# Norm and route in two halves at the three places where a norm stands alone

## The chip, the cores and the metric

One core of one Trainium2 chip. The metric is the device time of one execution, in microseconds (us); lower is better. Engines: TensorE (PE; its weight loads are listed as PEld), VectorE (DVE), ScalarE (ACT), GpSimd (POOL) and SyncE (SP), and 16 DMA engines that all queues share.

## The reference, cut to what matters

```python
def layernorm(x): return (x - mean(x)) / sqrt(var(x) + 1e-5)        # over the 128 features
def top1(x):   # 8 experts, each token goes to one
    e = argmax(softmax(x @ router_w.T))
    return square(relu(x @ expert_fc[e])) @ expert_proj[e].T
def top4(x):   # 32 experts, each token goes to four, and one shared expert for all tokens
    w, e = top_k(softmax(x @ router_w.T + bias), 4); w = w / sum(w)
    return sum_k w[k] * expert(e[k], x) + shared(x)
x = x + 0.5 * top1(layernorm(x))      # x: 16 x 256 tokens of 128 features
x = x + attention0(layernorm(x))
x = x + 0.5 * top1(layernorm(x))
x = x + 0.5 * top4(layernorm(x))
x = x + attention1(layernorm(x))
x = x + 0.5 * top4(layernorm(x))
```

## The kernel before, in words

The 4096 tokens lie on chip as 32 tiles of 128 (X), in 8 groups of 4 tiles. The six steps of the reference are six phases, `moe0, attn0, moe0, moe1, attn1, moe1`; each engine has its own instruction list, written out phase by phase (the functions `run` at the end of `build`), and the engines meet at semaphores alone. Within an engine the order is the order written.

A norm has two forms. Behind a MoE phase it is woven into that phase's end. In the first phase and behind either attention it **stands alone**, and these three places (the first `moe0` at the start, the second `moe0` behind `attn0`, the last `moe1` behind `attn1`) are what the change touches. There, VectorE works out the scales of all 32 tiles (`ln_scales`, L380 to L401). For each group it then centres four tiles into XN (`ln_center`, L407), TensorE transposes them (`ln_transpose`, L417), ScalarE copies the transposed rows to fp16 (`ln_half`, L423), VectorE takes the rest (`ln_rest`, L429), and TensorE multiplies by the router's weights (`ln_logits`, three matmuls for each tile, recorded at L298 to L300). VectorE's list has the centring of a group ahead of the rest of the group before it, so that its wait for ScalarE is covered; only at the first and the last group is it not.

Routing goes by two parts: part 0 is tiles 0 to 15 (groups 0 to 3), part 1 the others. `route_part` is a chain of small VectorE steps, each of which waits for the one before it; two TensorE steps come in between (`route_tensor`, L480 to L486). L578 ends the list of slots of a part (ROW), L581 its table of blocks. Before the change all 8 groups are normed, then part 0 is routed, then part 1.

What waits for the routes: POOL's `dispatch_pool` waits for ROW of a part (L623) and sends each tile of XN by one indirect DMA (L624) to its slots in memory: 16 for a part in `moe0`, 64 in `moe1`, part 0 first; POOL has nothing else to do there. SP's `blocks_sync` waits for all steps of both routes (L756) and for part 0's indirect DMAs to land (L757), then loads the first blocks of slots (L768). TensorE's `blocks_tensor` waits for all weight splits, both tables and a loaded block, and begins with transposes (L805). In the first phase the weights are split into two fp16 halves on ScalarE (L348) and VectorE (L353), on VectorE behind both routes; SP waits for the last split (L318) ahead of its first block load. In `moe1` TensorE does half of the shared expert (`shared_tensor`, L649 to L667; ScalarE's part is L710) between the routes and the blocks; it waits for both tables (L645).

Lines that the working touches: L407, L417, L423, L429 (norm), L513 or L509 (first step of a route), L578 (last step), L353 (splits), L624 (dispatch), L768 and L805 (first block), L710 (shared expert), L1042 (first activation of a block), L1097 (POOL's gather of results, an indirect DMA too).

Of the kernel before, what the change touches and what calls it, by code (L numbers as in the profile page):

```python
# [60 lines left out]
L0 = Moe("top1", E=8, K=1, J=2, H=512, parts=2)  # L61
# [40 lines left out]
def wait(eng, signal, n):  # L102

    if not is_static(n) or n > 0:
        eng.wait_ge(*signal.at(n))


def build(nc, a, out, phases=None):
    phases = phases or PHASES
    ctx = ExitStack()  # L110
    with ctx:
# [21 lines left out]
        IDF = sb("IDF", [P, P], F32)  # L133
        TRI = sb("TRI", [P, P], F16)
# [113 lines left out]
        def banks(b, n=1):  # L248
            return PS[:, b:b + n, :].rearrange("p b c -> p (b c)")
# [38 lines left out]
        splits = []  # L288
# [137 lines left out]
        def ln_rest(dve, g, at=0):  # L426

            dve.wait_ge(*ln_hi.at(g + 1))
            nc.vector.tensor_tensor(XT[:, g * 2 * GC + GC:(g + 1) * 2 * GC], banks(at + g % 2),  # L429
                                    XT[:, g * 2 * GC:g * 2 * GC + GC], ALU.subtract).then_inc(ln_xt.sem, 1)  # L430

        def ln_logits(pe, L, g):

            pe.wait_ge(*ln_xt.at(g + 1))
            for j in range(GT):
                x = [XT[:, g * 2 * GC + h * GC + j * P:g * 2 * GC + h * GC + (j + 1) * P] for h in range(2)]
                at = (g * GT + j) % L.tiles * L.E
                ins = product3(banks(2 + g * GT // L.tiles)[:, at:at + L.E], x,
                               [w[:, :] for w in RW[L.tag]])
            ins.then_inc(logits.sem, 1)  # L440

        def ln_vector(dve, first, link):
            if first:
                with dve.Fori(0, NG) as g:
                    for j in range(GT):
                        statistics(g * GT + j)
            dve.wait_ge(*consts.at(CONSTS))
            dve.wait_ge(*ln_stat.at(NT))
            ln_scales(link, 0, NT)
            for g in range(NG):  # L450
                ln_center(dve, g)
                if g > 0:
                    ln_rest(dve, g - 1)
            ln_rest(dve, NG - 1)

        def ln_scalar(act):
            for g in range(NG):
                ln_half(act, g)

        def ln_tensor(pe, L):  # L460

            if L:
                pe.wait_ge(*w_lo.at(FIRST if L is L0 else len(splits)))
            for g in range(NG):
                ln_transpose(pe, g)
                if L and g > 0:
                    ln_logits(pe, L, g - 1)
            if L:
                ln_logits(pe, L, NG - 1)

        LN_COUNTS = {ln_stat: NT, ln_norm: NG, ln_hi: NG, ln_tr: NG, ln_xt: NG}


        def route_tensor(pe, L):
            for q in range(L.parts):

                pe.wait_ge(*rt_choice.at(q + 1))
                wait(pe, rt_row, q)
                n = L.ET
                nc.tensor.matmul(banks(4)[:, :n], TRI[:, :], MH[:, :n], start=True, stop=True)  # L480
                nc.tensor.matmul(banks(6)[:, :n], ONES[:, :], MH[:, :n], start=True, stop=True
                                 ).then_inc(rt_pos.sem, 1)

                pe.wait_ge(*rt_bex.at(q + 1))
                wait(pe, rt_tab, q)
                nc.tensor.transpose(banks(5)[0:1, 0:P], BEX[:, :], IDF[:, :]).then_inc(rt_brow.sem, 1)  # L486

        def route_vector(dve, L):
            link = Chain(dve, rt_step)
            if L is L1:  # L490
                dve.wait_ge(*bias_loaded.at(16))
            for q in range(L.parts):
                dve.wait_ge(*logits.at((q + 1) * NG // L.parts))
                route_part(dve, L, q, link)
            assert link.n == route_steps(L)

        def route_part(dve, L, q, link):
            E, K, ET, TQ = L.E, L.K, L.ET, L.tiles
# [99 lines left out]
        def route_steps(L):  # L598

            return L.parts * (5 + (0 if L.K == 1 else 2) + 3 + 5 + 2 + 2 + 2 + 2 * L.K + 5 + (7 if L is L1 else 0))  # L600

        def route_scalar(act, L):
            if L is L1:
                ex = EX[:, :L.ET]
                for q in range(L.parts):
                    for n, v in enumerate((ex, W4[:, q * L.tiles:(q + 1) * L.tiles, :])):
                        act.wait_ge(*rt_shift.at(2 * q + n + 1))
                        nc.scalar.activation(v, v, ACT.Exp).then_inc(rt_exp.sem, 1)

        def carry_wait():  # L610

# [1463 lines left out]
        @block.scalar  # L2075
        def _(act):
            split_scalar(act, 0, FIRST)

            def run(ph, ready, n, nxt):
                if ready:  # L2080
                    for s, c in ready:
                        act.wait_ge(s, c)
                    ln_scalar(act)
                k = n + 1 if nxt else None
                if ph in ("moe0", "moe1"):
                    L = L0 if ph == "moe0" else L1
                    route_scalar(act, L)
                if n == 0:
                    split_scalar(act, FIRST, len(splits))
                if ph in ("moe0", "moe1"):  # L2090
                    if L is L1:
                        act.wait_ge(*rt_row.at(L.parts))
                        shared_scalar(act, 0)
                    if L is L1:
                        top4_scalar(act)
                    else:
                        blocks_scalar(act, L)
                    if L is L1:
                        shared_scalar(act, 1, k)
                    else:  # L2100
                        combine_scalar(act, k, nxt)
                if ph == "attn0":
                    attn0_scalar(act)
                if ph == "attn1":
                    attn1_scalar(act)
            each_phase(run)

        @block.vector
        def _(dve):
            nc.vector.memset(ZERO[:, :], 0.0).then_inc(zeros.sem, 1)  # L2110
            split_vector(dve, 0, FIRST)
            norm_link = Chain(dve, ln_step)

            def run(ph, ready, n, nxt):
                if ready:
                    for s, c in ready:
                        dve.wait_ge(s, c)
                    ln_vector(dve, n == 0, norm_link)
                k = n + 1 if nxt else None
                if ph in ("moe0", "moe1"):  # L2120
                    L = L0 if ph == "moe0" else L1
                    route_vector(dve, L)
                if n == 0:
# [12 lines left out]
        @block.tensor  # L2136
        def _(pe):
            for L in (L0, L1):
                L.regs = [[pe.alloc_register(f"{L.tag}_expert{u}_{j}") for j in range(L.J)] for u in range(4)]

            def run(ph, ready, n, nxt):
                layers = {"moe0": L0, "moe1": L1}
                if ready:
                    pe.wait_ge(*consts.at(CONSTS))
                    for s, c in ready:
                        pe.wait_ge(s, c)
                    ln_tensor(pe, layers.get(ph))
                k = n + 1 if nxt else None
                if ph in ("moe0", "moe1"):
                    L = L0 if ph == "moe0" else L1  # L2150
                    route_tensor(pe, L)
                    if L is L1:
                        shared_tensor(pe, 0)
                    if L is L1:
                        top4_tensor(pe)
                    else:
                        blocks_tensor(pe, L)
                    if L is L1:
                        shared_tensor(pe, 1, k)
                    else:  # L2160
                        combine_tensor(pe, k, layers.get(nxt), nxt)
                if ph == "attn0":
                    attn0_tensor(pe)
                if ph == "attn1":
                    attn1_tensor(pe)
            each_phase(run)


# [75 lines left out]
```

## Time and profile before

| what | value |
|---|---|
| runs before, median of 3 (lowest, highest) | 2298.1 us (2295.47, 2302.91) |
| the profiled execution, its own time | 2293.12 us |
| its span, first to last instruction | 2291.3 us |
| mean granted TensorE clock | 0.719 of full speed |
| busy: PE, PEld | 1262.1 us (55%), 918.9 us (40%) |
| busy: DVE, POOL, ACT | 1128.9 us (49%), 969.6 us (42%), 782.2 us (34%) |
| POOL's indirect DMAs, dispatch L624 and gather L1097 | 320 and 320 issues |

Rows of a timeline have the start in us from the span's first instruction, the busy time in us, the engine, the line, the operation, what it writes and reads, how many were merged (x), and in brackets the idle time of that engine just before, with what ended it. "remote" there means a release that the profile can't name. No engine is busy all the time; the phases follow one another, so a time is gained where a phase's first work comes earlier.

### The profile page before, as it was taken

The numbers are of one execution on the slowest core, as the hardware profiler recorded it, in microseconds if no ns is written. First come the engines' busy times: TensorE is split into PE (matmuls) and PEld (weight loads), VectorE is DVE, ScalarE is ACT, GpSimd is POOL, SyncE is SP. The second block draws the span as 40 slices with busy tenths as digits, with TensorE's granted clock in tenths as the row PEclk, the third lists the DMA queues.
The fourth block names the chain that finished last, engine by engine and source line by source line (L and its number), as shares of the span: only waits on it lengthen the run. The fifth ranks groups of instructions, "written<-read, shape, count | busy, mean of one in ns | idle before, by whom it ended". The sixth has DMA issues, their size and how long they took to land.

```text
span 2291.3 us, 34404 instructions
## 1 busy us (share of the span) xinstructions
PE 1262.1 (55%) x11513; PEld 918.9 (40%) x11545; DVE 1128.9 (49%) x2864; ACT 782.2 (34%) x1164; POOL 969.6 (42%) x1052
## 2 busy tenths in 40 slices
PE   2594687628613119937513487777732106937733
PEld 1484466528601007836401144444421004937511
DVE  6445576653584003314405699889877002413413
ACT  1242466504300004413201188888820002513300
POOL 0523254441317750043470166666616770052372
PEclk9997799859856559978756655555556658978966
DMA  7221244012201212423110000000001211424211
GB/s 288 83 78 63 83 146 154 15 42 74 63 12 50 70 41 96 146 86 121 63 53 6 10 2 2 3 3 2 2 1 39 70 53 59 148 82 129 88 52 53
DMA packets 100014, 150.60 MB, mean 66 GB/s; under 512 B 21408, under 2 KB 54816, under 8 KB 99104
## 3 DMA queue, kind: packets, MB, share of 16 engines
q1 hardware_dynamic: 58656, 75.30, 10.0%
q0 software_dynamic: 20480, 41.98, 5.9%
q10 hardware_dynamic: 20736, 31.47, 4.1%
q8 instruction: 84, 1.38, 0.3%
q14 instruction: 58, 0.48, 0.1%
HBM read 74.16 MB, written 74.45 MB: 65 GB/s over the span
## 4 chain that ended last, share of the span: by engine, by line
PE 33%; another core or an unknown queue 24%; DVE 18%; issue 14%; ACT 3%; SPq 3%; DMA 2%; POOL 1%; ACTq 0%; DVEq 0%; POOLq 0%
PE PS L908 7%; PE PS L930 3%; PE PS L845 2%; PE PS L298 2%; PE PS L300 2%; SPq L1308 2%; PE PS L299 2%; PE PS L916 2%; PE PS L1752 2%; PE PS L893 2%; DVE AREA L1918 1%; DVE X L1117 1%; PE PS L658 1%; PE PS L1768 1%
## 5 line engine op out<-in xcount | busy, mean ns | idle before, releaser
L1097 POOL DMA_INDIRECT AREA<-results_top,ROW x320 | 304.0, 950 | 625.1 <-DMA results_top<-AREA 411.8
L624 POOL DMA_INDIRECT slots_top<-XN,ROW x320 | 318.9, 997 | 292.6 <-DVE ROW L578 186.5
L740 DVE SCALAR_TENSOR_TENSOR AREA<-PS,AREA 128x512 f32<-128x512 f32 x64 | 43.8, 690 | 439.6 <-issue 255.0
L710 ACT ACTIVATE AREA<-PS 128x512 f32<-128x512 f32 x64 | 37.9, 597 | 480.5 <-remote 383.6
L1713 POOL TENSOR_TENSOR AREA<-AREA 128x1024 f16<-128x1024 f32 x64 | 151.4, 2366 | 91.9 <-ACT AREA L1853 91.7
L908 PE MATMUL PS<-WGU,AREA 128*128 x768 | 188.2, 389 | 2.3 <-ACT AREA L972 2.3
L1009 DVE SCALAR_TENSOR_TENSOR AREA<-PS,AREA 128x512 f32<-128x512 f32 x96 | 66.4, 692 | 247.9 <-ACT AREA L983 185.2
L930 PE MATMUL PS<-WD,AREA 128*128 x768 | 109.6, 289 | 107.8 <-DVE AREA L1004 101.3
L1942 DVE TENSOR_REDUCE AREA<-PS 128x4 f32<-128x1024 f32 x128 | 156.0, 1219 | 25.3 <-PE PS L1740 24.5
L1846 ACT ACTIVATE AREA<-PS,AREA 128x1024 f32<-128x1024 f32 x128 | 142.6, 1114 | 53.2 <-PE PS L1752 53.2
L930 PEld LDWEIGHTS PS<-WD,AREA 128*128 128x128 f32 x768 | 105.6, 202 | 117.6 <-DVE AREA L1004 45.6
L908 PEld LDWEIGHTS PS<-WGU,AREA 128*128 128x128 f32 x768 | 143.1, 197 | 19.6 <-ACT AREA L972 3.2
L1341 POOL TENSOR_TENSOR AREA<-AREA 128x1536 f16<-128x1536 f32 x32 | 92.9, 2904 | 101.2 <-ACT AREA L1556 101.2
L1853 ACT ACTIVATE AREA<-AREA 128x1024 f16<-128x1024 f32 x128 | 135.5, 1059 | 0.0
L417 PE MATMUL PS<-IDF,XN 128*128 128x128 f32 x192 | 49.2, 416 | 144.9 <-DVE XN L407 144.9
L298 PE MATMUL PS<-XT,SG 128*128 128x512 f16 x64 | 30.1, 470 | 177.9 <-issue 135.5
L666 PE MATMUL PS<-IDF,AREA 128*128 128x128 f32 x64 | 13.3, 342 | 197.0 <-ACT AREA L701 107.2
L1768 PE MATMUL PS<-AREA 128*128 (+1 forms) x1024 | 74.9, 178 | 71.3 <-ACT AREA L1874 35.4
L1768 PEld LDWEIGHTS PS<-AREA 128*128 128x128 f16 x1024 | 62.7, 104 | 127.0 <-issue 86.5
L845 PE MATMUL PS<-PJ,AREA 128*128 x768 | 100.1, 283 | 14.4 <-DVE AREA L1070 12.7
L1004 DVE COPY AREA<-PS 128x512 f32<-128x512 f32 x96 | 66.3, 691 | 79.4 <-remote 68.1
L1070 DVE SCALAR_TENSOR_TENSOR AREA<-PS,AREA 128x1024 f32<-128x1024 f32 x48 | 58.8, 1224 | 83.6 <-ACT AREA L1042 71.1
(260 smaller groups left out, 3653.8 us busy)
## 6 DMA issues: line engine op xcount, KB each, us to landing
AREA<-slots_top SPq DMA_DIRECT2D x96, 256.0 KB
results_top<-AREA ACTq DMA_DIRECT2D x96, 256.0 KB
slots_top<-ZERO SPq DMA_DIRECT2D x24, 512.0 KB, 3.1
AREA<-slots_top SPq DMA_DIRECT2D x48, 128.0 KB
results_top<-AREA ACTq DMA_DIRECT2D x48, 128.0 KB
AREA<-query_rows SPq DMA_DIRECT2D x48, 128.0 KB, 2.9
slots_top<-XN,ROW POOLq DMA_INDIRECT x320
AREA<-results_top,ROW POOLq DMA_INDIRECT x320
```

What stands on the lines that cost most here:

```text
L298: nc.tensor.matmul(psum, lhs[0], rhs[0], start=start, stop=False, **kw)
L624: nc.gpsimd.indirect_dma_start(out=L.xs[q], out_offset=bass.IndirectOffsetOnAxis(ap=ROW[:, n:n + 1], axis=0), in_=XN[:, t * D:(t + 1) * D] ...
L845: ins = nc.tensor.matmul(banks(6 + v)[:, j * D:(j + 1) * D], HF[:, v, hc:hc + P], w, start=c == 0, stop=c == L.HC - 1)
L908: ins = nc.tensor.matmul(o, XTF[:, v, j * P:(j + 1) * P], w, start=True, stop=True)
L930: ins = nc.tensor.matmul(banks(6 + v)[:, j * D:(j + 1) * D], HF[:, v, 4 * P + j * P:4 * P + (j + 1) * P], w, start=True, stop=True)
L1097: nc.gpsimd.indirect_dma_start(out=slots[L.tag][u][:, c * D:(c + 1) * D], out_offset=None, in_=L.ys[g * GT // L.tiles], in_offset=bass.Ind ...
L1341: nc.gpsimd.tensor_tensor(PB0[1][:, u % 2, :], PF[:, u % 2, :], PB0[0][:, u % 2, :], ALU.subtract).then_inc(a_plo.sem, 1)
L1713: nc.gpsimd.tensor_tensor(PB1[1][:, g, :], PF1[:, g, :], PB1[0][:, g, :], ALU.subtract).then_inc(b_plo[1].sem, 1)
L1768: nc.tensor.matmul(banks(6)[:, o:o + 17], p[0], v, start=k == 0, stop=False)
L1846: nc.scalar.activation(PF1[:, g, :], banks(4, 2), ACT.Exp, bias=LNSP[:, 0:1], scale=SCALE1).then_inc(b_exp.sem, 1)
L1853: nc.scalar.activation(PB1[0][:, g, :], PF1[:, g, :], ACT.Copy).then_inc(b_phi.sem, 1)
L1942: nc.vector.reduce_max(by_group(MX[:, c % 2, :], g), PS[:, 2:4, :].rearrange("p b (r k) -> p b r k", k=256), axis=AX.X).then_inc(b_max.sem, 1)
```

## The change

`ln_vector`, `ln_scalar`, `ln_tensor`, `route_tensor`, `route_vector` and `route_scalar` take the part `q`. The scales are still worked out for all tokens at once, ahead of part 0. Then each engine's list has groups 0 to 3 of the norm, part 0's route, groups 4 to 7, part 1's route. POOL's and SP's lists are as they were, and so is the norm behind a MoE phase. No arithmetic changes.

```diff
-        def ln_vector(dve, first, link):
-            if first:
+        def ln_vector(dve, first, link, q):
+            if first and q == 0:
                 with dve.Fori(0, NG) as g:
                     for j in range(GT):
                         statistics(g * GT + j)
-            dve.wait_ge(*consts.at(CONSTS))
-            dve.wait_ge(*ln_stat.at(NT))
-            ln_scales(link, 0, NT)
-            for g in range(NG):
+            if q == 0:
+                dve.wait_ge(*consts.at(CONSTS))
+                dve.wait_ge(*ln_stat.at(NT))
+                ln_scales(link, 0, NT)
+            first_group, end = q * NG // 2, (q + 1) * NG // 2
+            for g in range(first_group, end):
                 ln_center(dve, g)
-                if g > 0:
+                if g > first_group:
                     ln_rest(dve, g - 1)
-            ln_rest(dve, NG - 1)
+            ln_rest(dve, end - 1)
...
-        def ln_tensor(pe, L):
-
-            if L:
-                pe.wait_ge(*w_lo.at(FIRST if L is L0 else len(splits)))
-            for g in range(NG):
+        def ln_tensor(pe, L, q):
+
+            pe.wait_ge(*w_lo.at(FIRST if L is L0 else len(splits)))
+            first_group, end = q * NG // 2, (q + 1) * NG // 2
+            for g in range(first_group, end):
                 ln_transpose(pe, g)
-                if L and g > 0:
+                if g > first_group:
                     ln_logits(pe, L, g - 1)
-            if L:
-                ln_logits(pe, L, NG - 1)
+            ln_logits(pe, L, end - 1)
...
-        def route_vector(dve, L):
-            link = Chain(dve, rt_step)
+        def route_vector(dve, L, q):
+            link = Chain(dve, rt_step, q * route_steps(L) // L.parts)
             if L is L1:
                 dve.wait_ge(*bias_loaded.at(16))
-            for q in range(L.parts):
-                dve.wait_ge(*logits.at((q + 1) * NG // L.parts))
-                route_part(dve, L, q, link)
-            assert link.n == route_steps(L)
+            dve.wait_ge(*logits.at((q + 1) * NG // L.parts))
+            route_part(dve, L, q, link)
+            assert link.n == (q + 1) * route_steps(L) // L.parts
...
                 if ready:
                     for s, c in ready:
                         dve.wait_ge(s, c)
-                    ln_vector(dve, n == 0, norm_link)
                 k = n + 1 if nxt else None
                 if ph in ("moe0", "moe1"):
                     L = L0 if ph == "moe0" else L1
-                    route_vector(dve, L)
+                    for q in range(L.parts):
+                        if ready:
+                            ln_vector(dve, n == 0, norm_link, q)
+                        route_vector(dve, L, q)
```

`ln_scalar`, `route_tensor` and `route_scalar`, and the lists of ScalarE and TensorE, are changed in the same manner.

## Rows read from the trace of the kernel before

**Rows 1.** Page, the chain of work that ended last, by engine

```profile
PE 33%; another core or an unknown queue 24%; DVE 18%; issue 14%; ACT 3%; SPq 3%; DMA 2%; POOL 1%; ACTq 0%; DVEq 0%; POOLq 0%
```

**Rows 2.** Timeline of DVE, first phase: norm, both routes, weight splits

```profile
25.29 2.14 DVE L407 TENSOR_SCALAR XN<-X,MEAN,RSTD 128x128 f32<-128x128 f32 x8
...
33.55 0.68 DVE L429 TENSOR_TENSOR XT<-PS,XT 128x512 f16<-128x512 f32 x1
...
41.26 0.28 DVE L513 TENSOR_SCALAR AREA<-PS 128x128 f32<-128x128 f32 x1
...
52.01 0.27 DVE L513 TENSOR_SCALAR AREA<-PS 128x128 f32<-128x128 f32 x1
...
62.95 4.47 DVE L353 SCALAR_TENSOR_TENSOR FC<-AREA,FC 128x2048 f16<-128x2048 f32 x2
...
69.39 0.19 DVE L353 SCALAR_TENSOR_TENSOR RWtop<-AREA,RWtop 128x32 f16<-128x32 f32 x1 [0.16 <-ACT RWtop L348]
```

**Rows 3.** Timeline of PE, first phase: group 3's logits, the first block

```profile
34.60 0.21 PE L298 MATMUL PS<-RWtop,XT 128*128 128x8 f16 x1
...
34.94 0.17 PE L300 MATMUL PS<-RWtop,XT 128*128 128x8 f16 x1
...
81.32 1.14 PE L805 MATMUL PS<-IDF,AREA 128*128 128x128 f32 x4 [20.46 <-DMA AREA<-slots_top]
```

**Rows 4.** Timelines of POOL and SP, first phase: dispatch, first block loads

```profile
52.89 1.19 POOL L624 DMA_INDIRECT slots_top<-XN,ROW  x1 [50.65 <-DVE ROW L578]
...
63.38 5.50 POOL L624 DMA_INDIRECT slots_top<-XN,ROW  x1 [0.30 <-issue]
...
76.84 0.97 POOL L624 DMA_INDIRECT slots_top<-XN,ROW  x1 [0.30 <-issue]
...
79.16 29.15 SPq L768 DMA_DIRECT2D AREA<-slots_top  x12
```

**Rows 5.** Timelines of DVE, POOL, PE and ACT, second `moe0`

```profile
469.63 0.28 DVE L513 TENSOR_SCALAR AREA<-PS 128x128 f32<-128x128 f32 x1
...
481.16 1.03 POOL L624 DMA_INDIRECT slots_top<-XN,ROW  x1 [38.16 <-DVE ROW L578]
...
500.21 0.96 POOL L624 DMA_INDIRECT slots_top<-XN,ROW  x1 [0.30 <-issue]
...
504.65 1.25 PE L805 MATMUL PS<-IDF,AREA 128*128 128x128 f32 x4 [15.34 <-DMA AREA<-slots_top]
...
520.38 1.02 ACT L1042 ACTIVATE AREA<-PS 128x1024 f32<-128x1024 f32 x1 [14.05 <-remote]
```

**Rows 6.** Timelines of POOL, PE and ACT, last `moe1`; last two rows: earlier `moe1`

```profile
1728.59 1.04 POOL L624 DMA_INDIRECT slots_top<-XN,ROW  x1 [53.14 <-DVE ROW L578]
...
1758.84 0.58 PE L298 MATMUL PS<-XT,SG 128*128 128x512 f16 x1 [9.72 <-DVE BTAB L581]
...
1767.18 0.60 ACT L710 ACTIVATE AREA<-PS 128x512 f32<-128x512 f32 x1 [0.70 <-PE PS L300]
...
1892.49 0.96 POOL L624 DMA_INDIRECT slots_top<-XN,ROW  x1 [0.30 <-issue]
...
1904.58 0.60 ACT L710 ACTIVATE AREA<-PS 128x512 f32<-128x512 f32 x1 [36.53 <-remote]
...
845.07 0.96 POOL L624 DMA_INDIRECT slots_top<-XN,ROW  x1 [0.30 <-issue]
...
856.49 0.60 ACT L710 ACTIVATE AREA<-PS 128x512 f32<-128x512 f32 x1 [37.20 <-remote]
```

**Rows 7.** Timelines of DVE and POOL, both `moe0` phases' ends: centring beside the gather

```profile
186.18 2.17 DVE L407 TENSOR_SCALAR XN<-X,MEAN,RSTD 128x128 f32<-128x128 f32 x8
...
186.29 0.96 POOL L1097 DMA_INDIRECT AREA<-results_top,ROW  x1 [0.30 <-issue]
...
615.25 2.14 DVE L407 TENSOR_SCALAR XN<-X,MEAN,RSTD 128x128 f32<-128x128 f32 x8
...
617.62 0.95 POOL L1097 DMA_INDIRECT AREA<-results_top,ROW  x1 [1.49 <-issue]
```

More of the change, by code:

```diff
@@ L453, in ln_vector, with ln_scalar @@
                     ln_rest(dve, g - 1)
-            ln_rest(dve, NG - 1)
-        def ln_scalar(act):
-            for g in range(NG):
+            ln_rest(dve, end - 1)
+        def ln_scalar(act, q):
+            for g in range(q * NG // 2, (q + 1) * NG // 2):
                 ln_half(act, g)
-        def ln_tensor(pe, L):
-            if L:
-                pe.wait_ge(*w_lo.at(FIRST if L is L0 else len(splits)))
-            for g in range(NG):
+        def ln_tensor(pe, L, q):
+            pe.wait_ge(*w_lo.at(FIRST if L is L0 else len(splits)))
+            first_group, end = q * NG // 2, (q + 1) * NG // 2
+            for g in range(first_group, end):
@@ L465, in ln_tensor @@
                 ln_transpose(pe, g)
-                if L and g > 0:
+                if g > first_group:
                     ln_logits(pe, L, g - 1)
-            if L:
-                ln_logits(pe, L, NG - 1)
+            ln_logits(pe, L, end - 1)
         LN_COUNTS = {ln_stat: NT, ln_norm: NG, ln_hi: NG, ln_tr: NG, ln_xt: NG}
-        def route_tensor(pe, L):
-            for q in range(L.parts):
[L477 to L486, printed above, removed]
@@ L488, in route_vector, with route_tensor @@
-        def route_vector(dve, L):
-            link = Chain(dve, rt_step)
+        def route_tensor(pe, L, q):
+            pe.wait_ge(*rt_choice.at(q + 1))
+            wait(pe, rt_row, q)
+            n = L.ET
+            nc.tensor.matmul(banks(4)[:, :n], TRI[:, :], MH[:, :n], start=True, stop=True)
+            nc.tensor.matmul(banks(6)[:, :n], ONES[:, :], MH[:, :n], start=True, stop=True
+                             ).then_inc(rt_pos.sem, 1)
+            pe.wait_ge(*rt_bex.at(q + 1))
+            wait(pe, rt_tab, q)
+            nc.tensor.transpose(banks(5)[0:1, 0:P], BEX[:, :], IDF[:, :]).then_inc(rt_brow.sem, 1)
@@ L490, in route_vector @@
+        def route_vector(dve, L, q):
+            link = Chain(dve, rt_step, q * route_steps(L) // L.parts)
             if L is L1:
                 dve.wait_ge(*bias_loaded.at(16))
-            for q in range(L.parts):
-                dve.wait_ge(*logits.at((q + 1) * NG // L.parts))
-                route_part(dve, L, q, link)
-            assert link.n == route_steps(L)
+            dve.wait_ge(*logits.at((q + 1) * NG // L.parts))
+            route_part(dve, L, q, link)
+            assert link.n == (q + 1) * route_steps(L) // L.parts
@@ L600, in route_steps, with route_scalar @@
             return L.parts * (5 + (0 if L.K == 1 else 2) + 3 + 5 + 2 + 2 + 2 + 2 * L.K + 5 + (7 if L is L1 else 0))
-        def route_scalar(act, L):
+        def route_scalar(act, L, q):
             if L is L1:
                 ex = EX[:, :L.ET]
[L605 to L608, printed above, removed]
+                for n, v in enumerate((ex, W4[:, q * L.tiles:(q + 1) * L.tiles, :])):
+                    act.wait_ge(*rt_shift.at(2 * q + n + 1))
+                    nc.scalar.activation(v, v, ACT.Exp).then_inc(rt_exp.sem, 1)
         def carry_wait():
@@ L2082, in run @@
                         act.wait_ge(s, c)
-                    ln_scalar(act)
                 k = n + 1 if nxt else None
@@ L2086, in run @@
                     L = L0 if ph == "moe0" else L1
-                    route_scalar(act, L)
+                    for q in range(L.parts):
+                        if ready:
+                            ln_scalar(act, q)
+                        route_scalar(act, L, q)
                 if n == 0:
@@ L2121, in run @@
                     L = L0 if ph == "moe0" else L1
-                    route_vector(dve, L)
+                    for q in range(L.parts):
+                        if ready:
+                            ln_vector(dve, n == 0, norm_link, q)
+                        route_vector(dve, L, q)
                 if n == 0:
@@ L2146, in run @@
                         pe.wait_ge(s, c)
-                    ln_tensor(pe, layers.get(ph))
                 k = n + 1 if nxt else None
@@ L2150, in run @@
                     L = L0 if ph == "moe0" else L1
-                    route_tensor(pe, L)
+                    for q in range(L.parts):
+                        if ready:
+                            ln_tensor(pe, L, q)
+                        route_tensor(pe, L, q)
                     if L is L1:
```

## The prediction

> **What bounds the kernel now.** I read the page first: the chain that ended last is TensorE for a third, and for a quarter something that the profile can't name [rows 1]; no engine fills the span, so I looked at each of the three places by itself, in the timelines of VectorE, POOL, SP and TensorE, asking what ends last before the first block.
>
> First phase: VectorE norms from 25.29 to 41.26, routes part 0 to 52.01 and part 1 to 62.95, then splits weights until 69.58 [rows 2]. POOL sends part 0 in 16 indirect DMAs, the first at 52.89, right behind part 0's list, the last ending at 77.81; SP's first load goes out at 79.16, and TensorE, idle for 20.46, begins at 81.32 [rows 3, 4]. So the block waits for part 0's dispatch, not for part 1's route and not for the splits: 8 us of slack on VectorE.
>
> Second `moe0`: the same without splits. The first of the 16 issues at 481.16, the last ends at 501.17, TensorE begins at 504.65 [rows 5], 3.48 behind; part 1's route ended near 491.3 (469.63 and the two route lengths of rows 2, 10.75 and 10.94).
>
> Last `moe1`: 128 issues, from 1728.59 to 1893.45. TensorE begins the shared expert at 1758.84 behind both routes and runs promptly for some 8 us, until ScalarE's activation at 1767.18. From there releases come tens of us late, and the last late one, after 36.53 us, is at 1904.58, 11.1 behind POOL's last issue. In the earlier `moe1` it is the same: 856.49, 10.5 behind the end at 846.02 [rows 6]. What holds the release isn't named by the profile; that it ends 10.5 to 11.1 behind the dispatch in both phases is what I use. Here too the dispatch sets the end.
>
> **What the change does to VectorE.** It adds and removes no work, it moves groups 4 to 7 behind part 0's route. A half ends with a drain: group 3's rest is done at 34.23 [rows 2], and its 12 logits matmuls, 34.60 to 35.11, take 0.5 us [rows 3]. There they stood behind the transposes of group 5, which no longer lie ahead of them; I take 34.23 + 0.57 = 34.8 for the start of part 0's route (bounds 34.75 and 35.15). It started at 41.26, so part 0 is 6.5 us earlier. Half a norm takes 34.8 − 25.29 = 9.5; two take 19.0 where the whole took 15.97, as two drains and one more start of the pipeline are uncovered. So part 1's route ends 3.0 us later (2.9 to 3.7), and so does all behind it on VectorE: the splits in the first phase, both tables for TensorE everywhere.
>
> Behind which wait does what stand? On TensorE, groups 4 to 7 now stand behind part 0's two waits in `route_tensor`; both end within part 0's route, before VectorE centres group 4, so nothing is late. On ScalarE, the second half stands behind part 0's two exponentials (last `moe1` alone), which wait for early steps of the same route; and the first phase's weight splits on ScalarE come behind the second half, still well before VectorE needs them. The repeated waits for split weights and bias are for things long done: nothing. The statistics and scales stay where they are: nothing. POOL's and SP's lists are unchanged, but POOL now issues beside VectorE's second half and not only beside part 1's route.
>
> **What that neighbour costs POOL.** The trace of before has no dispatch beside a centring, but it has gathers. Eight centrings at 186.18 leave the issue at 186.29 at 0.96 and the gap ahead of it at 0.30, as everywhere; eight at 615.25 stand ahead of one gap of 1.49, 1.2 more than usual [rows 7]. So between 0 and 1.2 for eight; I take 1.2 for the whole half of 16. A much longer VectorE step does hold POOL: the issue at 63.38 took 5.50 beside the split of FC, which is busy for 4.47 from 62.95 [rows 2, 4]. The bound on the other side is that all 16 centrings hold POOL: 16 x 2.14/8 = 4.3 us.
>
> The Trainium skill (SBUF — State Buffer, Who interferes with whom) says that VectorE and GpSimd share one port pair, that a tensor_scalar between SBUF operands can take both of its ports, and that whoever comes second waits for the whole instruction. By that the 4.3 would be the price rather than the 1.2; the rows at 186.18 speak against it.
>
> **The sum.** First phase: dispatch of part 0 would start at 52.89 − 6.5 = 46.4. Without the 4.5 us that the issue at 63.38 lost, its 16 issues end at 66.8, just as the splits begin (62.95 + 3.0 = 66.0); if the last one is caught by them it ends near 71.5 and has landed by 72.8. The splits end at 69.58 + 3.0 = 72.6, and SP waits for them. So the bound changes hands, to the splits: load at 72.6, first transposes 2.16 later (79.16 to 81.32 before), 74.8. Gain 6.5. If two issues are caught, some 1.5 less.
>
> Second `moe0`: dispatch 6.5 earlier, 1.2 lost beside the centring: 5.3 earlier. Part 1's route ends at 491.3 + 3.0 = 494.3, part 0's dispatch at 501.17 − 5.3 = 495.9, so the dispatch is still last. Gain 5.3 (2.2 to 6.5). ScalarE's first activation then waits 14.05 for a release [rows 5]; I leave that as it is, since the work around it moves as one.
>
> Last `moe1`: the dispatch ends 5.3 earlier, the late release with it, at 1899.3. TensorE begins the shared expert 3.0 later, so it has 8.3 us less in which to get on; at the pace behind 1767 that is about half a piece of 6 matmuls. I count one piece done later at full pace, 1.4 us (6 matmuls and their activation). Gain 3.9.
>
> Together 6.5 + 5.3 + 3.9 = 15.7. The profiled execution took 2293.1, so 2277.4; it stands 5.0 below the median of the runs, and against that median the forecast is 2298.1 − 15.7 = 2282.4. What lies behind these places (blocks, gathers, attention) moves as a whole; the dispatch of part 1 starts earlier by as much as its blocks do.
>
> **The rivals.**
> - *The lateness in the shared expert goes by the dispatch's age.* It set in 38.6 us after the first issue and 8.3 after TensorE's start [rows 6]; the trace can't tell which counts. TensorE will now start 1761.8 − 1722.1 = 39.7 after the first issue. If the age counts, the prompt stretch of 8.3 us is lost and its four pieces are done behind the dispatch. Last `moe1`: 8.3 − 5.3 = 3.0 slower; total 8.8 gain, 2289.3. For it: both `moe1` phases show one onset; against it: in the second `moe0` the late release comes within a few us of TensorE's start, 24 us after the first issue [rows 5].
> - *The centring holds POOL for its whole time*, 4.3 at each place. First phase 5.0 (two issues caught), second `moe0` 2.2, last `moe1` 6.5 − 4.3 − 1.4 = 0.8: 8.0 gain, 2290.1. Against it: [rows 7]. It is also what the rule of the Trainium skill above would do.
> - *POOL holds VectorE* (the slower side). The second half's 16 centrings each wait for an issue of 0.96 [rows 5]: 15.4 us more on VectorE, ahead of part 1's route. First phase 15.4 − 6.5 = 8.9 slower; second `moe0`, where part 1's route then ends 1.6 before its slack is used up: 15.4 − 1.6 − 5.3 = 8.5 slower; last `moe1`: the prompt stretch is lost, 3.0 slower. Sum 20 slower, 2318. It decides from some 9 us on VectorE. Against it: eight centrings beside a gather took 2.17, without one 2.14 [rows 2, 7].
> - That the change doesn't do what it says: the order on VectorE is the order written, and part 0 needs only groups 0 to 3. I give it nothing.
>
> **How the numbers follow.** Forecast 0.58, age of the dispatch 0.17, POOL held 0.12, VectorE held 0.07, and 0.06 that another late release eats the gain. The predicted time is the first, 2282. Low end: the 14.05 wait of rows 5 may shrink as its neighbours shift, up to some 11 us: 2271. High end: the first two rivals, at 2289 and 2290, and the runs before spread over 7.4 us; with the last two left out, 2299. A measurement of this kernel tells some 0.3% (6.9 us) from no change. Faster by more than that: 0.54 of the forecast, whose gain is over twice that, and about half of each of the next two (0.085 and 0.055), 0.68. Within it: the rest of these three and half of the last, 0.22. Slower: VectorE held and the other half of the last, 0.10.
>
> **What would show it.** Right: L513 of part 0 near 34.8 with the second half behind 45.5; the first issue of L624 near 46.4, 474.7 and 1722; L805 near 74.8, and 5 us earlier than its neighbours in the second `moe0`; the wait of SP in the first phase ended by the splits; the last late L710 10 to 11 us behind POOL's last issue. Wrong: L407 beside L624 longer than 0.28 each, or issues of L624 over 1 us beside it; a first L710 in the last `moe1` that is late at once. The whole is wrong if the first block at any of the three places doesn't follow part 0's dispatch or the splits.

## The result and the profile after

The changed kernel took 2322.1 us (median of 10 runs), the kernel before 2297.1 beside it: ratio 1.0104, 95% interval 1.0087 to 1.0120. It is 25 us slower, where 15.7 us of gain were forecast. The profiled execution of the changed kernel took 2316.9 (span 2315.1, before 2291.3).

Where the 23.8 us of span went is read from the first centring of each stand-alone norm and from the first gather behind it. The first phase lost 7.2: the second `moe0`'s norm starts at 460.84 instead of 453.66. The second `moe0` gained 4.6 (its first gather moves from 568.9 to 571.5, 2.6 late where the phase began 7.2 late), and the rest of that lateness is gone by the last `moe1`, whose norm starts at 1684.22 instead of 1684.15. (From the earlier `moe1`'s first gather to that norm this execution took 3.7 less. The change doesn't touch the stretches with the attentions, but their time varies: from the first phase's first gather to the second `moe0`'s norm it is 318.6 us in the trace before and 312.0 in that of the kernel halves-moe0-only below. So places are compared within themselves.) In the last `moe1` the whole 23.7 is lost: the first gather stands at 2039.7 instead of 2015.8. Line numbers are one or two lower after the change: L512 answers to L513 before, L622 to L624, L803 to L805, L708 to L710, L1040 to L1042.

The timelines of VectorE, POOL and TensorE in the changed kernel's first phase, which answer to [rows 2 to 4]; a number in brackets is the idle time ahead of a row and what ended it:

```profile
34.67 0.29 DVE L512 TENSOR_SCALAR AREA<-PS 128x128 f32<-128x128 f32 x1 [0.57 <-PE PS L300]
45.44 2.27 DVE L407 TENSOR_SCALAR XN<-X,MEAN,RSTD 128x128 f32<-128x128 f32 x8
46.32 1.36 POOL L622 DMA_INDIRECT slots_top<-XN,ROW  x1 [44.09 <-DVE ROW L577]
55.77 0.69 DVE L429 TENSOR_TENSOR XT<-PS,XT 128x512 f16<-128x512 f32 x1 [2.97 <-issue]
65.82 0.96 POOL L622 DMA_INDIRECT slots_top<-XN,ROW  x1 [0.30 <-issue]
69.46 0.29 DVE L512 TENSOR_SCALAR AREA<-PS 128x128 f32<-128x128 f32 x1 [12.99 <-remote]
80.22 4.47 DVE L353 SCALAR_TENSOR_TENSOR FC<-AREA,FC 128x2048 f16<-128x2048 f32 x2
89.01 1.24 PE L803 MATMUL PS<-IDF,AREA 128*128 128x128 f32 x4 [10.87 <-DMA AREA<-slots_top]
```

Part 0 goes as forecast: its route starts at 34.67, the first issue at 46.32. Then the second half of the norm, which starts at 45.44, drags. Its last remainder is at 55.77, and VectorE waits another 12.99 us for the logits of part 1. They come at 69.46, 2.7 us behind the end of POOL's part 0 (65.82 + 0.96). The route of part 1, the weight splits and with them the first block (89.01, before 81.32) follow late.

The same in the second `moe0` (VectorE, POOL, ScalarE), which answers to [rows 5]:

```profile
481.11 2.12 DVE L407 TENSOR_SCALAR XN<-X,MEAN,RSTD 128x128 f32<-128x128 f32 x8
500.91 0.95 POOL L622 DMA_INDIRECT slots_top<-XN,ROW  x1 [0.30 <-issue]
504.84 0.29 DVE L512 TENSOR_SCALAR AREA<-PS 128x128 f32<-128x128 f32 x1 [8.71 <-remote]
515.88 0.95 POOL L622 DMA_INDIRECT slots_top<-XN,ROW  x1 [14.01 <-DVE ROW L577]
521.89 1.02 ACT L1040 ACTIVATE AREA<-PS 128x1024 f32<-128x1024 f32 x1 [2.65 <-PE PS L300]
```

And in the last `moe1` (POOL, VectorE, ScalarE, TensorE), which answers to [rows 6]:

```profile
1722.33 1.04 POOL L622 DMA_INDIRECT slots_top<-XN,ROW  x1 [46.81 <-DVE ROW L577]
1723.97 2.14 DVE L407 TENSOR_SCALAR XN<-X,MEAN,RSTD 128x128 f32<-128x128 f32 x8
1743.71 0.60 ACT L423 ACTIVATE XT<-PS 128x512 f16<-128x512 f32 x1 [10.79 <-remote]
1745.32 0.19 PE L300 MATMUL PS<-RWtop,XT 128*128 128x32 f16 x1
1801.97 0.96 POOL L622 DMA_INDIRECT slots_top<-XN,ROW  x1 [0.30 <-issue]
1806.85 0.69 DVE L508 SCALAR_TENSOR_TENSOR AREA<-PS,BIAS 128x512 f32<-128x512 f32 x1 [61.82 <-remote]
1837.14 0.96 POOL L622 DMA_INDIRECT slots_top<-XN,ROW  x1 [34.21 <-DVE ROW L577]
1922.89 0.60 ACT L708 ACTIVATE AREA<-PS 128x512 f32<-128x512 f32 x1 [26.70 <-remote]
```

This is the same pattern with part 0's 64 issues instead of 16. The matmuls of the last logits stand in the trace at 1745, some of the twelve rows a little later than the one shown; VectorE goes on with them at 1806.85, 61.82 us after it was ready and 3.9 behind the end of POOL's last issue of part 0. Then POOL itself stands idle for 34.21 us until part 1's list is there. Before, its 128 issues followed each other without a hole.

The Trainium skill (Perfetto Trace Analysis, Tensor Engine Instruction) says that the end of a TensorE row is estimated from the instruction's size, and that the semaphore update goes out once PSUM has acknowledged the bytes. The rows at 1745 and 1806.85 are in keeping with it: who reads only the ends of TensorE's rows sees no delay here.

TensorE's clock doesn't explain it. The view of busy time by stretch (us, then PE, PEld, DVE, ACT, POOL busy with counts, granted clock, DMA share, GB/s) of the changed kernel:

```profile
46.00:67.00 21.00, 6.14 (x64) 4.61 (x64) 6.43 (x19) 6.50 (x7) 15.89 (x16) 1.00 0.14 48
1727.00:1803.00 76.00, 4.33 (x58) 3.17 (x56) 4.65 (x12) 1.79 (x3) 57.63 (x61) 0.50 0.15 52
```

The clock was at 2.4 GHz in the first stretch and at 1.2 in the second; the logits were late in both. What the two stretches share is POOL's dispatch.

### The profile page after: what moved, and what is told of

It is laid out like the page before. It is cut to its first block, busy times and chain, and to the rows that moved or that the text cites. A ratio compares the mean times of both kernels' runs of the same rounds, so it can differ in the third digit from the quotient of the medians.

```text
span 2315.1 us, 34404 instructions
## 1 busy us (share of the span) xinstructions
PE 1264.2 (55%) x11513; PEld 917.6 (40%) x11545; DVE 1129.1 (49%) x2864; ACT 781.2 (34%) x1164; POOL 964.2 (42%) x1052
## 4 chain that ended last, share of the span: by engine, by line
PE 34%; another core or an unknown queue 26%; DVE 19%; issue 11%; ACT 4%; SPq 3%; DMA 2%; POOL 1%; ACTq 0%; DVEq 0%; POOLq 0%
PE PS L906 7%; PE PS L928 3%; PE PS L298 3%; PE PS L843 2%; PE PS L300 2%; PE PS L299 2%; SPq L1306 2%; PE PS L914 2%; PE PS L1750 2%; DVE X L1115 2%; PE PS L891 2%; DVE XN L407 1%; DVE AREA L1916 1%; PE PS L1766 1%
## 5 line engine op out<-in xcount | busy, mean ns | idle before, releaser
L622 POOL DMA_INDIRECT slots_top<-XN,ROW x320 | 315.3, 985 | 335.5 <-DVE ROW L577 231.1
L708 ACT ACTIVATE AREA<-PS 128x512 f32<-128x512 f32 x64 | 37.8, 597 | 427.3 <-remote 317.8
L423 ACT ACTIVATE XT<-PS 128x512 f16<-128x512 f32 x48 | 28.4, 597 | 235.5 <-PE PS L417 181.4
```

The costliest lines, as they stand in the source:

```text
L622: nc.gpsimd.indirect_dma_start(out=L.xs[q], out_offset=bass.IndirectOffsetOnAxis(ap=ROW[:, n:n + 1], axis=0), in_=XN[:, t * D:(t + 1) * D] ...
```

## The experiments

Ratios are to the kernel before, measured in the same round, with the 95% interval in brackets.

**Where the loss lies.** Two kernels are the changed one with the whole norm put back at one kind of place: halves-moe0-only has it in the last `moe1`, halves-moe1-only in both `moe0` phases. The diff is cut to VectorE's list; the others are changed in the same manner.

```diff
+        def norm_span(L, q):
+            if L is L0:            # halves_moe1_only: if L is L1
+                return [(q * NG // 2, (q + 1) * NG // 2)]
+            return [(0, NG)] if q == 0 else []
-                            ln_vector(dve, n == 0, norm_link, q)
+                            for span in norm_span(L, q):
+                                ln_vector(dve, n == 0, norm_link, *span)
```

> Halves in the two moe0 phases alone, the whole norm ahead of the routes in the last moe1, as before. Theory A (the price is paid where TensorE's second half runs beside a long dispatch): the norm of the last moe1 starts at 1684.2 in both traces, so the two moe0 phases together cost nothing: 2297 (2292 to 2302), ratio to before 0.998 to 1.002; part 1's first route step still waits for TensorE some 9 to 13 us in both moe0 phases. Rival S (the change costs the same at each place where it is made): two thirds of 24.9 us, 2314.

> Halves in the last moe1 alone, the whole norm as before in the two moe0 phases. Theory A: the whole loss is here, 1917.6 - 1893.45 = 24 us: 2321 (2316 to 2326), ratio 1.0105; part 1's first route step waits some 62 us for TensorE and starts 3 to 5 us behind the end of part 0's dispatch. Rival S: one third of the loss, 2305.

Measured: 1.0016 (1.0002 to 1.0031) and 1.0080 (1.0064 to 1.0095). The two `moe0` phases nearly cancel, the last `moe1` carries most of the loss: 18 us by ratio, and in the trace of halves-moe1-only 23.5 at the place itself (355.1 us from the first centring to the first gather, before 331.7). In halves-moe0-only part 1's route waits 12.87 and 10.08 us for the logits, as expected. The rival of equal shares falls.

One expectation missed. In halves-moe1-only the wait is 52.02, not 62, and it ends 8.9 us before the end of part 0's dispatch, not behind it. Then VectorE's own small steps come late too. VectorE and POOL there (L511 and L521 answer to L509 and L519 before):

```profile
1786.89 0.69 DVE L511 SCALAR_TENSOR_TENSOR AREA<-PS,BIAS 128x512 f32<-128x512 f32 x1 [52.02 <-issue]
1793.80 0.09 DVE L521 MATCH_VALUE_LOAD I<-M,AREA 128x8 f32 x1 [1.20 <-issue]
1794.84 0.96 POOL L625 DMA_INDIRECT slots_top<-XN,ROW  x1 [0.30 <-issue]
```

The route from its first step to POOL's first issue of part 1 takes 42.2 us here, where it takes 30.3 in the changed kernel (1806.85 to 1837.14) with POOL idle beside it. So the lateness can end before the dispatch does, and it isn't TensorE's alone.

**Taking the neighbour away.** The second half stays where the change put it, but POOL waits for the logits of part 1: ahead of its first indirect DMA, behind six or behind twelve.

```diff
                 if n % (L.tiles * L.K) == 0:
                     pool.wait_ge(*rt_row.at(q + 1))
+                if n == 0:             # six_then_hold: n == 6; twelve_then_hold: n == 12
+                    pool.wait_ge(*logits.at(NG))
```

> As the changed kernel, but POOL sends nothing of part 0 before TensorE has made the logits of part 1. Theory A (TensorE's second half is late because POOL's dispatch runs beside it): without that neighbour the second half takes 9.5 us as the first does, part 1's first route step starts within 1 us of the last remainder of the norm, and the dispatch starts 9.5 us behind part 0's list, which is 2 to 3 us later than before at each place: 2304 (2299 to 2310). Rival B (POOL held VectorE): the same time, but then VectorE's centring would be seen to shorten from 0.28 to 0.27 each by this edit, a part of a microsecond in all, and not its waits. Rival C (the second half is late by its place behind part 0's route, whatever POOL does): the waits of 13, 9 and 62 us stay, the dispatch waits for them, and the time is some 2380.

> As the changed kernel, but POOL sends six of part 0's indirect DMAs and then waits for the logits of part 1. Theory A, with a lateness that needs the dispatch to run: six issues take 7.6 us, the second half 9.5, so TensorE is at most a few us late and catches up as soon as POOL pauses; the dispatch loses 2 to 5 us of the 6.5 that it starts earlier, 2 to 4 us gained at each place: 2289 (2284 to 2296). Rival D (once TensorE is late it stays late, or each issue costs it a fixed time that it works off later): logits 10 us or more behind the pause, 2305 or more.

> As six-then-hold, but POOL sends twelve of part 0's indirect DMAs (15 us) before it waits for part 1's logits. Theory A: TensorE gets on when POOL pauses, so the logits come 3 to 5 us behind the twelfth issue and not 62 us late; POOL's pause is as long as with six, part 1's route 7 us later than with six, which counts in the two moe0 phases alone: 2284 (2278 to 2292). Rival F (the lateness is a debt that grows with the number of issues and is paid in full): logits 8 us or more behind the twelfth issue, each dispatch 5 us or more later than with six, 2293 or more.

With no issue ahead of the logits: 2309.3, ratio 1.0050 (1.0031 to 1.0069). VectorE and POOL in that kernel, first phase and last `moe1`:

```profile
53.92 0.69 DVE L429 TENSOR_TENSOR XT<-PS,XT 128x512 f16<-128x512 f32 x1 [0.93 <-ACT XT L423]
55.19 0.29 DVE L512 TENSOR_SCALAR AREA<-PS 128x128 f32<-128x128 f32 x1 [0.58 <-PE PS L300]
1738.77 0.69 DVE L508 SCALAR_TENSOR_TENSOR AREA<-PS,BIAS 128x512 f32<-128x512 f32 x1 [0.67 <-PE PS L300]
1739.53 1.04 POOL L624 DMA_INDIRECT slots_top<-XN,ROW  x1 [58.59 <-PE PS L300]
```

and the busy time of the two stretches in which its second half runs:

```profile
46.00:55.00 9.00, 5.74 (x64) 4.57 (x64) 6.64 (x20) 3.50 (x5) 0.00 (x0) 1.00 0.01 2
1729.00:1738.00 9.00, 5.47 (x52) 4.23 (x52) 6.98 (x21) 2.39 (x4) 0.00 (x0) 0.50 0.00 0
```

The waits of 12.99 and 61.82 us are 0.58 and 0.67, at the same place in the order and at the same clocks. So rivals B and C fall: it is the dispatch beside it that makes the second half late. The time is inside its range, 5 us above the middle. Counted from each norm's first centring, the dispatch starts 3.0, 3.0 and 5.4 us later than before; the last is the longest because some 2.5 us of VectorE's route steps stand between part 0's list and the second half in `moe1`.

With six issues ahead: 2278.0, ratio 0.9909 (0.9893 to 0.9925), below the range expected. The logits are at most a few us late and come as soon as POOL pauses:

```profile
53.60 0.97 POOL L624 DMA_INDIRECT slots_top<-XN,ROW  x1 [0.30 <-issue]
56.25 0.69 DVE L429 TENSOR_TENSOR XT<-PS,XT 128x512 f16<-128x512 f32 x1 [2.94 <-ACT XT L423]
57.52 0.29 DVE L512 TENSOR_SCALAR AREA<-PS 128x128 f32<-128x128 f32 x1 [0.58 <-PE PS L300]
57.76 0.97 POOL L624 DMA_INDIRECT slots_top<-XN,ROW  x1 [3.19 <-PE PS L300]
1718.44 0.69 DVE L508 SCALAR_TENSOR_TENSOR AREA<-PS,BIAS 128x512 f32<-128x512 f32 x1 [0.67 <-PE PS L300]
1718.62 0.96 POOL L624 DMA_INDIRECT slots_top<-XN,ROW  x1 [3.96 <-PE PS L300]
```

More was gained than expected because the second `moe0` took 14.7 us less (first centring to first gather 100.6, before 115.3): ScalarE's wait of 14.05 [rows 5] is 2.69 there.

With twelve: 2284.5, ratio 0.9965 (0.9949 to 0.9982). In the last `moe1` the logits come 4.2 us behind the end of the twelfth issue (1728.98 + 0.96, then 1734.09), where 64 issues in a row made VectorE wait 61.82 for them. So the delay isn't a debt that each issue adds to and that is worked off later: with a pause it ends within a few us.

**What kind of pause it takes.** In the kernel with six issues the wait for the logits is replaced by one for the landing of these six; and in the kernel before, POOL waits for part 0's landing ahead of part 1.

```diff
+                if n == 6:             # pause_between_parts: n == L.tiles * L.K
+                    pool.wait_ge(*dp_sent[0].at(16 * n))
```

> As six-then-hold, but behind the sixth indirect DMA of part 0 POOL waits only until these six have landed, not for the logits. The landing takes 2 to 4 us (as behind every fourth one of part 1). Theory P1 (any pause of that length clears TensorE): the two forms differ by less than 4 us, 2278 (2273 to 2283). Rival P2 (POOL has to stay quiet until TensorE's last release): the rest of the second half falls beside the dispatch again, and in the last moe1 part 1's route waits for the end of part 0's 64: 2300 to 2320.

> The kernel before (whole norm ahead of both routes), but POOL waits for part 0's indirect DMAs to land before it sends part 1's. Six-then-hold gained 14.6 of its 20 us in the second moe0, more than the 6.5 by which a half norm can start the dispatch earlier. Theory P (a pause of POOL lets TensorE's late releases through): ScalarE's wait of 14.05 us in the second moe0 falls to some 3, the rest stays: 2288 (2284 to 2293), ratio 0.995 to 0.997. Rival E (the 14.6 comes from the earlier start): no gain, and the 2 to 3 us of each pause are lost where the dispatch sets the end: 2298 to 2304.

The first: 2274.2, ratio 0.9934 (0.9910 to 0.9957), with a pause of 1.53 us instead of 3 to 4. In the last `moe1`, where 58 more issues follow, POOL resumes at 1714.78 and part 1's logits are there at 1717.69. So POOL need not wait until the logits are there. The second: 0.9982 (0.9960 to 1.0004), no difference that can be told, though the one wait went as theory P has it: ScalarE's wait in the second `moe0` is 3.02 (at 510.18) instead of 14.05 [rows 5]. In its trace that place takes 10.3 us less, and the last `moe1` 3.6 more.

A pause doesn't always help at once. In the kernel before, the 14.05 us of [rows 5] end at 520.38 though POOL pauses for 1.53 from 513.02 to 514.55. There TensorE's own matmul rows start with gaps that the same matmuls don't have in the first phase:

```profile
511.77 0.22 PE L299 MATMUL PS<-AREA,FC 128*128 128x128 f16 x1 [1.20 <-issue]
513.20 0.22 PE L300 MATMUL PS<-AREA,FC 128*128 128x128 f16 x1 [1.21 <-issue]
```

The next two put such pauses everywhere, behind every fourth issue of both parts in `moe0` (before: part 1 alone) and behind every eighth in `moe1`, in the changed kernel and in the one before; a forerunner kept the six and the hold.

```diff
-                every = (0, 4)[q] if L is L0 else 0
+                every = 4 if L is L0 else 8      # six_and_pace_moe1: (0, 4)[q] if L is L0 else 8
```

> Six-then-hold, and in both moe1 phases POOL also waits behind every eighth indirect DMA until it has landed. Before, the shared expert's blocks follow some 32 us behind the end of the dispatch, as the shared expert is late. Theory P: 16 pauses of 2 to 3.5 us lengthen each dispatch by 30 to 55 us, but the shared expert runs promptly beside it and part 0's blocks start before part 1's dispatch ends: per moe1 phase 30 us and up to half of the blocks gained for some 40 lost: 2240 (2200 to 2290). Rival (TensorE stays late beside a paced dispatch): the two dispatches lengthen the time by their pauses, 2340 to 2390.

> The changed kernel with a paced dispatch and no hold: POOL waits for the landing behind every fourth indirect DMA in moe0 (before: part 1 alone) and behind every eighth in moe1. A landing wait stood at 1.53 in the trace of six-and-pace, where an issue's gap is 0.30, so it costs 1.2 us. Theory P (pauses of 1 to 2 us are enough for TensorE, wherever they stand): the same as six-and-pace, 0.9625 of before, 2206 (2198 to 2216); part 1's first route step starts at most 5 us behind the last remainder of the norm. Rival (the hold until the logits is what counts): part 1's logits late by 10 us or more, 2225 or more.

> The kernel before (whole norm ahead of both routes) with the same pauses as halves-paced. It tells what the halves are worth by themselves once TensorE is no longer late: theory W (the prediction's reasons hold apart from TensorE's lateness): 6.5 us less start of each dispatch, of which 4 to 6.5 reach the end at each place: 12 to 19 us slower than halves-paced, 2221 (2215 to 2228). Rival N (the halves are worth nothing, as the work behind them is bound elsewhere): within 4 us of halves-paced.

Measured, in the order of the three: 2205.8, ratio 0.9625 (0.9594 to 0.9656); 2197.3, 0.9594 (0.9553 to 0.9634); 2210.6, 0.9648 (0.9607 to 0.9690). In halves-paced VectorE waits 4.59 us for the logits of part 1 in the last `moe1`, and the first block of the first phase is at 76.50 (forecast for the change: 74.8). The medians of the last two differ by 13.3, within theory W: about what the halves are worth with little of the lateness. It is a rough figure: the six runs of each, 2190 to 2208 and 2204 to 2223, overlap a little. By the two traces the halves give 8.9, 7.1 and 8.7 at the three places, from first centring to first gather.

Then the length of the burst in `moe1` (`every = 4` and `6` there), and the kernel before with fours:

> As halves-paced, with a landing wait behind every fourth indirect DMA in moe1 too. 16 more pauses of 1.2 us lengthen each moe1 dispatch by 20 us. With pauses of eight TensorE's blocks beside the dispatch still took some 12 us each where they take 3.4 behind it. Theory P: shorter bursts make them prompter by more than 20 us per phase: 2190 (2170 to 2205). Rival (the blocks beside the dispatch wait for its end as much as before): 40 us slower, 2245.

> As halves-paced-by-four, with a landing wait behind every sixth indirect DMA in moe1. By four, the first gather follows the last dispatch at once, so the dispatch itself is the bound: 10 pauses fewer of 1.23 us save 12 us in each of two phases if TensorE still keeps up: 2094 (2085 to 2105). Rival (TensorE is late again between pauses of six, as between pauses of eight): its blocks follow behind the dispatch, between the two measured, 2130 to 2180.

> The kernel before with the pauses of halves-paced-by-four: what the halves are worth where the dispatch sets the end and TensorE is prompt. Theory W: each dispatch starts 6.5 us earlier by the halves, less 0 to 2 lost beside it, so without the halves 3 x 4.5 to 3 x 6.5 slower, 2118 + 16 = 2134 (2129 to 2140), a difference as between the two kernels paced by eight (13.3). Rival N: no difference, 2118 +- 4.

Measured: 2118.0, 0.9229 (0.9191 to 0.9268); 2160.0, 0.9441 (0.9413 to 0.9469); 2140.4, 0.9349 (0.9327 to 0.9371). Fours are far better than forecast, and the forecast for sixes went to its rival: the blocks follow behind the dispatch again. In the two `moe1` phases POOL stands idle between its last issue and its first gather for 1.5 us with fours, 34.9 and 41.2 with sixes, 76.2 and 60.6 with eights, 122.7 and 122.4 without pauses. The same stretch of the earlier `moe1`'s dispatch, first in the kernel before:

```profile
681.00:846.00 165.00, 33.94 (x95) 12.22 (x95) 36.77 (x115) 8.41 (x14) 126.09 (x128) 0.58 0.17 57
```

and in the halves paced by four:

```profile
681.00:846.00 165.00, 114.92 (x630) 85.03 (x631) 53.60 (x96) 47.00 (x81) 98.38 (x102) 0.84 0.34 108
```

There POOL's first gather stands at

```profile
872.30 0.97 POOL L1095 DMA_INDIRECT AREA<-results_top,ROW  x1 [1.54 <-DMA slots_top<-XN,ROW]
```

POOL issues a fifth less, TensorE starts 630 matmul rows instead of 95, and the gather follows the dispatch at once; before it came 123 us behind it (846.0 to 968.7). The mean granted clock of the stretch is 0.84 instead of 0.58, so a part of the gain there may be the clock's. Halves against whole norm is here 0.012 of the time by the two ratios, 27 us, with intervals that allow 14 to 41, and 14.6 us by the two spans (2122.1 and 2136.7); by places it is 5.5, 7.0 and 2.4.

**A gap or the landing.** In halves-paced each added pause becomes small additions of POOL on a spare tile, two or eight (the diff is shortened; `i` counts the additions).

```diff
-                    pool.wait_ge(*dp_sent[q].at(...))
+                    for _ in range(2):               # halves_spare_eight: 8
+                        nc.gpsimd.tensor_tensor(SPARES[0:1, i:i + 1], HALFNEG[0:1, 0:1], HALFNEG[0:1, 0:1], ALU.add)
```

> As halves-paced, but each added pause is two small additions of POOL on a spare tile (0.6 us each in these traces) instead of a wait for the landing: POOL issues nothing for 1.2 us while earlier transfers may still be under way. Theory Q (what delays TensorE is POOL issuing, so any gap in the issues does): within 5 us of halves-paced. Rival R (the transfers under way delay TensorE, and they must land first): TensorE late as in the changed kernel, 2270 to 2330.

> As halves-paced, but each added pause is eight small additions of POOL on a spare tile. In the run with two of them they took 0.17 us each, not 0.6, so that pause was only 0.2 us longer than an ordinary gap and didn't test what it was meant to; eight make a gap of about 1.5 us between issues, as long as a landing wait, but nothing waits for the transfers. Theory Q (a gap in the issues is enough): as halves-paced, 0.959 of before, 2198 (2188 to 2212). Rival R (POOL has to see the landing, a gap alone does nothing): part 1's logits late by 10 us or more in the last moe1, 2280 to 2325.

With two: 2310.4, ratio 1.0071 (1.0043 to 1.0099). The two take 0.33 us together, so the gap was hardly longer than an ordinary one, and this run tests little; VectorE still waits 42.30 for the logits in the last `moe1`. With eight: 2237.2, ratio 0.9768 (0.9746 to 0.9790), between the two expectations. POOL and VectorE there, last `moe1`:

```profile
1704.10 1.20 POOL L630 TENSOR_TENSOR SPARES<-HALFNEG 1x1 f16<-1x1 f32 x8
1705.45 0.98 POOL L623 DMA_INDIRECT slots_top<-XN,ROW  x1 [0.15 <-issue]
1708.19 0.69 DVE L509 SCALAR_TENSOR_TENSOR AREA<-PS,BIAS 128x512 f32<-128x512 f32 x1 [9.54 <-remote]
```

The wait for the logits is 9.54, where a landing wait gives 4.59 and no pause 61.82. A gap in the issues does much of it, a landing wait more. But the gap is 1.36 us and the landing wait 1.53, so whether the landing or the longer gap does the rest isn't shown. Neither theory stands alone.

## Why the prediction was wrong

**Right: the earlier start of part 0.** Route at 34.67 (34.8 forecast), first issues at 46.32 (46.4) and 1722.33 (1722.1); in the second `moe0` at 481.89, which is 474.7 plus the 7.2 lost before.

**The step that failed: "two [halves] take 19.0 where the whole took 15.97".** It costed the second half at the pace of the first, 9.5 us, though the change puts it beside the dispatch. It took 24.0, 23.7 and 82.9 us (45.44 to 69.46, 481.11 to 504.84, 1723.97 to 1806.85). The prediction looked for the price of this neighbour on VectorE and POOL, and used TensorE's late releases of [rows 5, 6] for the shared expert alone. But the second half too goes through TensorE, twice a group, and the working checked only what its steps wait for ("so nothing is late"). The rows needed were there; the question "which of the moved steps are TensorE's?" was not asked. With POOL held, the same second half has waits of 0.58 and 0.67: the neighbour is the cause.

**What followed from it.** Part 1's route ended far more than 3.0 later. First phase: the bound did go to the splits, as forecast, but these came 14.2 later than forecast with the first block (89.01 for 74.8): 7.2 lost instead of 6.5 gained. Last `moe1`: POOL ran dry between the parts for 34.21 us, 23.7 lost instead of 3.9 gained. Second `moe0`: 4.6 gained instead of 5.3, but by another way. Behind the hole of 14.01 in POOL's issues ScalarE's wait of 14.05 was 2.65, as it was 3.02 behind the pause between the parts; the prediction had left that in its low end. These three misses, 13.7 + 27.6 + 0.7, are 42, against 40 between 2282 and 2322.

**The term for POOL beside the centring: too large.** From the first issue to the end of the sixteenth it took 20.46 us in the first phase (46.32 to 66.78) and 19.97 in the second `moe0` (481.89 to 501.86), where it took 20.01 in [rows 5]: 0.45 and nothing, not 1.2.

**The rival "POOL holds VectorE"** had nearly the time (2318) and the place, a second half late ahead of part 1's route, and not the mechanism, so that nearness is luck: eight centrings took 2.27 beside the dispatch and 2.14 without. The Trainium skill's rule on the port pair that VectorE and GpSimd share (SBUF — State Buffer, Who interferes with whom) would, where a centring takes both ports, make one of the two wait for whole instructions; the trace shows 0.13 us for eight.

**The release behind the dispatch.** Forecast at 10 to 11 us behind POOL's last issue; it was 5.2 (1917.65 to 1922.89). So this was no constant to build on; presumably it depends on where TensorE stands when POOL stops. The stretch ahead of it was read too short as well: in the trace before, L710 still runs at 1771.39 and 1775.68 after waits of 3.6 and 3.7, and the first wait of tens of us (29.55) ends at 1805.83. So these begin some 17 us behind TensorE's start, not 8.

**The gain without that step** is of the size forecast (15.7), as far as it can be told: the halves are worth 13.3 us between the kernels paced by eight (24.7 by the three places of their traces), and 15 to 27 between those paced by four. The fastest version measured is the change with fours, 2118.0.

## What to carry over

For every step that a change moves beside new work, go through all engines that the step uses, with the slowest example of that company in the trace; the ends of an engine's own rows are not enough where the waits of others show that its work arrives late. When an engine of no obvious relation holds up another, first try short pauses in it: here waits of 1.5 us behind every fourth issue made one loop longer and the kernel before 6.5% shorter by themselves, five times or more what the reordering gives. Here what the reordering is worth could be seen only with that neighbour out of the way: the same halves lose 25 us without pauses and gain some 13 to 27 with them.

## What the runs showed of the hardware

While POOL issues indirect DMAs back to back (0.96 us and a gap of 0.30), the work of TensorE reaches other engines late, in the last `moe1` by up to 61.82 us, and at either clock. Some of these waits end in the middle of a dispatch (29.55 us at 1805.83 in the trace before); the last late one of a dispatch mostly ends 2 to 11 us behind POOL's last issue. With POOL held the waits for the logits are 0.58 and 0.67. VectorE's centrings work on beside the issues, but its small index steps late in a long dispatch don't (gaps of 1.2 to 2.5 us in halves-moe1-only; none of that kind beside the start of the dispatch before, from 1730.23). So for the longest waits it isn't separated whether TensorE finishes late or VectorE takes note late; the gaps between TensorE's own rows at 511.77 and 513.20 show that TensorE is held at least in some places.

Pauses of 1.53 us for the landing shorten the waits: behind every fourth issue the gather follows the dispatch at once, behind every sixth or eighth it comes 35 to 76 us after it. What in the chip is held up isn't shown. The Trainium skill (SBUF — State Buffer, SBUF: two separate sides) has engine ports and DMA ports that don't contend; by that the place would not be SBUF's data ports, and no run here tried it.
